# Six score products in another order, with one transfer for each bf16 part of queries or keys

## The diff under test

The parts stand in another order in the rows. Where a part has several places, these are now evenly spaced, so that a slice names them and one DMA writes them all, with its source repeated. The places of each of the three parts are these:

| | queries before | keys before | queries after | keys after |
|---|---|---|---|---|
| layers 0 and 2 | (0, 3, 5), (1, 4), (2) | (0, 1, 2), (3, 4), (5) | 3:6, 0:2, 2 | 1:4, (0, 4), 5 |
| layer 1 | (0, 2), (1, 3), (4) | (2, 3), (1, 4), (0) | the same | the same |

```diff
-    "qk_parts": (("POOL", 3.1), ("SP", 3.8), ("DMA", 2.0)), "rope": (("PE", 0.95),), "rope_mul": (("DVE", 0.7),),
-    "rope_out": (("DVE", 0.7), ("ACT", 0.7)), "rope_parts": (("POOL", 3.1), ("SP", 6.0), ("DMA", 2.0)),
+    "qk_parts": (("POOL", 3.1), ("SP", 2.0), ("DMA", 2.3)), "rope": (("PE", 0.95),), "rope_mul": (("DVE", 0.7),),
+    "rope_out": (("DVE", 0.7), ("ACT", 0.7)), "rope_parts": (("POOL", 3.1), ("SP", 3.8), ("DMA", 2.3)),
...
-            self.q_seq, self.k_seq = ((0, 2), (1, 3), (4,)), ((2, 3), (1, 4), (0,))
+            self.q_at, self.k_at = (slice(0, 3, 2), slice(1, 4, 2), slice(4, 5)), (slice(2, 4), slice(1, 5, 3), slice(0, 1))
...
-            self.q_seq, self.k_seq = ((0, 3, 5), (1, 4), (2,)), ((0, 1, 2), (3, 4), (5,))
+            self.q_at, self.k_at = (slice(3, 6), slice(0, 2), slice(2, 3)), (slice(1, 4), slice(0, 5, 4), slice(5, 6))
...
-                        for dd, r0, nr, seq in to:
-                            for m in seq[k]:
-                                e.dma_start(dd[b, m, :, tc], src[r0:r0 + nr, :]).then_inc(parts_sem[b][t], 16)
+                        for dd, r0, nr, at in to:
+                            o = dd[b, at[k], :, tc].rearrange("m p c -> p m c")
+                            e.dma_start(o, src[r0:r0 + nr, :].unsqueeze(1).broadcast_to((nr, o.shape[1], 512))).then_inc(parts_sem[b][t], 16)
```

More of the change, by code:

```diff
@@ L230, in qkv @@
         ly = LAYERS[L]
-        nq, nk = (sum(len(m) for m in x) for x in (ly.q_seq, ly.k_seq))
         yield from take("qkv")
@@ L240, in qkv @@
                 yield t1
-                cleared[s] = parts("qk", L, b, c, which, 128, (nq, nk)[which], s, t1)
+                cleared[s] = parts("qk", L, b, c, which, 128, 3, s, t1)
                 yield t
@@ L252, in qkv @@
                 yield t1
-                cleared[s] = parts("rope", L, b, c, 2, 64, nq + nk, s, t1)
+                cleared[s] = parts("rope", L, b, c, 2, 64, 6, s, t1)
                 yield t
@@ L1671, in sync @@
                     if kind == "qk_parts":
-                        to = [((QD, KD)[which], 0, 128, (ly.q_seq, ly.k_seq)[which])]
+                        to = [((QD, KD)[which], 0, 128, (ly.q_at, ly.k_at)[which])]
                         g.wait_ge(qk_cut, s.n)
                     else:
-                        to = [(RQD, 0, 32, ly.q_seq), (RKD, 32, 32, ly.k_seq)]
+                        to = [(RQD, 0, 32, ly.q_at), (RKD, 32, 32, ly.k_at)]
                         g.wait_ge(rope_cut, s.n)
                     for k, src in enumerate((sp[:, 0:512], sp[:, 512:1024], low)):
-                        for dd, r0, nr, seq in to:
-                            for m in seq[k]:
-                                e.dma_start(dd[b, m, :, tc], src[r0:r0 + nr, :]).then_inc(parts_sem[b][t], 16)
+                        for dd, r0, nr, at in to:
+                            o = dd[b, at[k], :, tc].rearrange("m p c -> p m c")
+                            e.dma_start(o, src[r0:r0 + nr, :].unsqueeze(1).broadcast_to((nr, o.shape[1], 512))).then_inc(parts_sem[b][t], 16)
                 elif kind == "spread":
@@ L1724, in build @@
                 L, b, c, which = s.a
-                ly = LAYERS[L]
-                nq, nk = (sum(len(m) for m in x) for x in (ly.q_seq, ly.k_seq))
                 key = (b, s.more["slot"])
-                running[key] = running.get(key, 0) + 16 * (nq, nk, nq + nk)[which]
+                running[key] = running.get(key, 0) + 16 * (3, 3, 6)[which]
                 for t in range(2):
```

## What the kernel has to compute

```python
qkv = x @ wi.T + bi                                  # layer 0; layer 2 without a bias
scores = jnp.einsum('bhqd,bhkd->bhqk', q, k) / jnp.sqrt(hd)
attn = jax.nn.softmax(scores, axis=-1)
o = jnp.einsum('bhqk,bhkd->bhqd', attn, v)
```

## The kernel as it stood

| | before |
|---|---|
| median of 3 runs | 2854.5 us (2845.34 to 2855.99) |
| the profiled execution | 2851.06 us |
| its span | 2849.2 us |
| PE busy | 2400.0 us, 84% |
| DVE busy | 1862.2 us, 65% |
| ACT busy | 1749.8 us, 61% |
| POOL busy | 940.1 us, 33% |
| mean granted clock of TensorE | 0.954 of full speed |
| DMA moved | 202.54 MB in 153945 packets |

### Profiler output for the unedited kernel

One profiled execution on the slowest core, in us unless ns is written; L12 is line 12 of the kernel. 1 busy time (PEld: TensorE's weight loads), 2 busy tenths in 40 slices (PEclk: granted clock), 3 DMA queues, 4 the chain that ended last, 5 costly groups with the idle time before them and its releaser, 6 DMA issues.

```text
span 2849.2 us, 43944 instructions
## 1 busy us (share of the span) xinstructions
PE 2400.0 (84%) x15830; PEld 905.9 (32%) x15830; DVE 1862.2 (65%) x2692; ACT 1749.8 (61%) x3591; POOL 940.1 (33%) x1573
## 2 busy tenths in 40 slices
PE   2489988888988999898989989978989988988934
PEld 1222222222312344453434434422223423423414
DVE  6588987787787555445445545568987687687410
ACT  1158877777766755554545545547877777777721
POOL 5063023264254236437414215104113213213222
PEclk9589999999999999999999989989999999999967
DMA  2332012212322321341231221111112312312304
GB/s 71 127 124 68 27 31 77 71 45 81 92 62 67 101 60 39 111 125 30 83 110 38 75 73 53 56 47 38 50 30 81 106 39 78 106 31 67 93 27 153
DMA packets 153945, 202.54 MB, mean 71 GB/s; under 512 B 26033, under 2 KB 105777, under 8 KB 153553
## 3 DMA queue, kind: packets, MB, share of 16 engines
q1 hardware_dynamic: 135328, 138.84, 16.3%
q0 software_dynamic: 17536, 59.58, 6.7%
q10 hardware_dynamic: 864, 1.30, 0.1%
HBM read 138.17 MB, written 57.93 MB: 69 GB/s over the span
## 4 chain that ended last, share of the span: by engine, by line
PE 31%; DVE 8%; ACT 5%; DMA 3%; SPq 3%; issue 2%; POOL 1%; ACTq 0%; POOLq 0%; DVEq 0%
PE bank L1014 10%; DVE small L1319 6%; PE unit L895 5%; PE bank L873 3%; ACT PB L1160 3%; PE bank L870 2%; PE bank L871 2%; PE bank L1077 2%; PE bank L1067 1%; SPq L1656 1%; DMA XSB<-x_sorted 1%; DMA RK<-rk_parts 1%; PE bank L968 1%; SPq L1659 1%; PE bank L1026 1%
## 5 line engine op out<-in xcount | busy, mean ns | idle before, releaser
L1319 DVE TENSOR_REDUCE small<-unit 128x1 f32<-128x1024 f32 (+7 forms) x1536 | 1587.6, 1064 | 629.9 <-PE unit L898 375.3
L1160 ACT ACTIVATE PB<-bank 128x512 f32<-128x512 f32 (+2 forms) x2816 | 1432.7, 574 | 679.3 <-PE bank L873 306.5
L895 PE MATMUL unit<-RK 61*128 61x512 bf16 (+4 forms) x2816 | 883.5, 374 | 160.7 <-DVE small L1319 108.4
L1014 PE MATMUL bank<-PB,VP 128*32 128x512 f32 (+3 forms) x5632 | 778.4, 586 | 13.6 <-ACT PB L1160 7.3
L873 PE MATMUL bank<-RK 64*128 64x512 bf16 x2048 | 677.0, 386 | 74.6 <-ACT PB L1160 41.5
L895 PEld LDWEIGHTS unit<-RK 61*128 61x128 bf16 (+1 forms) x2816 | 210.4, 95 | 609.8 <-DVE small L1319 302.3
L873 PEld LDWEIGHTS bank<-RK 64*128 64x128 bf16 x2048 | 154.5, 93 | 505.6 <-ACT PB L1160 323.9
L1542 POOL CAST small<-small 128x8 bf16<-128x8 f32 x192 | 37.2, 194 | 771.9 <-DVE small L1319 673.6
L870 PE MATMUL bank<-RK 128*128 128x512 bf16 (+3 forms) x768 | 253.8, 333 | 10.8 <-DMA RK<-nms 4.0
L871 PE MATMUL bank<-RK 128*128 128x512 bf16 (+3 forms) x768 | 253.7, 332 | 0.0
L1580 POOL DMA_INDIRECT WX<-in_experts,WI x108 | 103.7, 961 | 308.7 <-DVE XSB L1439 163.8
(11 more groups left out here) (177 smaller groups left out, 2114.0 us busy)
## 6 DMA issues: line engine op xcount, KB each, us to landing
q_parts<-SC SPq DMA_DIRECT2D x136, 128.0 KB, 1.8
k_parts<-SC SPq DMA_DIRECT2D x136, 128.0 KB, 1.8
RK<-q_parts SPq DMA_DIRECT2D x128, 96.0 KB
RK<-k_parts SPq DMA_DIRECT2D x128, 96.0 KB
RK<-rq_parts SPq DMA_DIRECT2D x48, 192.0 KB
RK<-rk_parts SPq DMA_DIRECT2D x48, 192.0 KB
XSB<-x_sorted SPq DMA_DIRECT2D x40, 192.0 KB, 4.2
y_sorted<-XSB SPq DMA_DIRECT2D x40, 192.0 KB, 2.6
```

Of the source, the lines that this page charges most:

```text
L895: p = e.matmul(unit[k // 2 - 2][:, c0:c1], slot(L, u, 0, 0, rows)[:, 128 * qt:128 * qt + 128], slot(L, u, 1, 0, rows)[:, c0:c1], start=Tru ...
L1014: p = e.matmul(bank[k][32 * j:32 * j + 32, c0:512], VP[:, 8 * (pr // 8) + kt, 9 * h:9 * h + 32], prob(L, t)[:, c0:512], start=(kt == 0), s ...
L1160: e.activation(prob(L, t)[:, c0:512], bank[k][:, c0:512], ACT.Exp, scale=LAYERS[L].scale).then_inc(bank_free[k], 1)
L1319: e.tensor_reduce(small[:, u % 4, qt:qt + 1], unit[k // 2 - 2][:, 0:128 * (qt + 1) if LAYERS[L].causal else 1024], AX.X, ALU.max, negate=T ...
```

## Forecast, written ahead of the run

TensorE and the two engines emptying its banks were taken as the bound; 1.4 to 2.8 us at layer 0's start plus 3 us later queueing, about 5 us saved, nothing for the order, gave 2849 us, range 2828 to 2870.

## Measured

The kernel now needs 0.58% less time.

The changed kernel takes 2832.19 us (median of 6 runs, 2823.65 to 2851.06) against 2854.99 us for the kernel before (6 runs). The ratio is 0.9942, 95% interval [0.9923, 0.9961]: 11 to 22 us less, in the middle about 17 us.

A forecast was written before the change was run, and what follows sets the result against it.

The forecast's parts named there:

- likeliest class: Whole kernel: time within 0.5% of the kernel before, chance 0.60.
- Where the chain runs: Whole span: TensorE, busy 84%, and the two engines emptying its banks bound it; SyncE's issuing queue has 3%.
- The saved issue time: SyncE's queue, queries and keys: 0.7 to 1.4 us saved a tile, 35 to 70 us over 48 tiles, nearly all slack.
- What of it lies on the path: Layer 0's start and later queueing: about 5 us of the saved issue time shortens the kernel.
- the start of layer 0: TensorE idle 15.96 us until first keys are fetched: one buffer reuse and the last write shorten, 1.4 to 2.8 us.
- later queueing: SyncE's queue after layer 0's start: sends and fetches behind part writes go earlier, 3 us, an estimate.
- The order: Side work between the scores everywhere: shorter assumed SyncE times move it, perhaps 10 to 15 us either way, sign unknown.
- The rival: Expert and projection steps land where TensorE waits longer for transfers: 20 us net added, 2875 us; slower by over 0.5%: 0.16.

## Review

### Why the time fell inside the predicted range but beyond the likeliest class

The main cause of the measured gain, 0.9942 of the time before, is the new order of work that two changed entries of the ordering program's cost table bring about, and to a smaller part the fewer transfers. The kernel before with the two entries alone changed took 2841.5 us against 2849.63 (ratio 0.9957). With the fewer transfers alone, in the old order, it took 2846.0 us (ratio 0.9969). The intervals of these two ratios overlap; the medians give 8.1 and 3.6 us, and compared at equal mean clock of TensorE, by a line fitted through all runs, it is 11.2 ± 1.4 and 4.0 ± 1.4 us. A third order, from costs moved 0.1 us the other way and with every transfer as before, took 2838.2 us (ratio 0.9940).

**Where the chain runs: right.** The prediction said that TensorE and the engines that empty its banks set the time and that the issuing queue has slack. The profile after has the same shares of the chain (PE 32%, DVE 8%, ACT 5%, SyncE's queue 3%). The queue still waits 465.8 us for ScalarE before its sends.

**The saved issue time: right in its bounds.** The prediction put three writes at 1.4 to 2.1 us for six at 2.79. They take 1.56 to 2.10 us at layer 0's start. A transfer to two or three places is issued about as fast as one to a single place: the median for queries went from 447 to 480 ns. The landing takes longer, a median of 2.6 us where it was 1.8, over all part writes; such a transfer also carries two or three times the bytes, and that this is the reason is not shown.

**What of it lies on the path: right in size, partly by luck.** The prediction gave 1.4 to 2.8 us to the start of layer 0, as one earlier reuse of a scratch buffer and one shorter last write, and 3 us to later queueing, 5 us in all. With the fewer transfers alone the first output came 1.7 us earlier in the trace and TensorE's wait for the first keys went from 15.96 to 14.70 us (14.47 with the whole change). The parts were others. The time from the last projection (110.24 before, 110.56 with the whole change) to the second pair of writes (115.03 and 115.06) fell by only 0.3 us. That pair's writes took 1.9 us less, 3.85 us for 5.74. The wait from their end to the first fetch behind them grew from 1.4 to 2.2 us, a longer landing that the prediction left out. The fewer transfers alone measured 4.0 ± 1.4 us at equal clock. Where in the trace the rest of those 4 us lies is not shown: after the first output no stretch gained steadily, and so the 3 us for later queueing are not borne out as such.

**The order: this is the step that failed.** The prediction said that the new order could move the time 10 to 15 us either way "with nothing in the rows that gives the sign", and so put nothing for it into the sum. The size was right (11 us at equal clock). The sign could have been suspected, which is an argument from hindsight. The trace of before holds one wait of 9.83 us in which TensorE, the bounding engine, stands before an output projection whose input was just being made, in the middle of full-clock work. That wait comes with one list of side steps that was forced into the order at once; with only this forcing put off, 2.99 us of it was left. One may expect that an order which is unlucky at such a point gets better more often than worse when it is shuffled. The row was in the waits by line (TensorE at the output projection, L1026, waited 28.4 us in 5 times), and it wasn't read as something that the order could lose. The runs agree with this, few as they are. The stretch around the stall takes 35.6 us in both kernels with the old order and 25.0 us in all three with an order in which the experts of that list end early: the whole change, its cost table alone, and a table moved by 0.1 us the other way, which took 2838.2 us (ratio 0.9940). A table moved by 0.1 us towards the truth kept the stall and gained nothing (1.0005). Thus in these runs the gain went with the order that was drawn, and not with better cost figures.

**The rival,** that the new order puts expert and projection steps where TensorE waits longer, with 2875 us, was the right mechanism with the wrong sign: the projection's wait went away.

**The number.** The predicted 2849 us is 17 us above the median of 2832.19, which lies inside the range of 2828 to 2870, 4 us above its lower end. Within 0.5% was called likeliest, with 0.60, and faster by more had 0.24. The ratio of 0.9942 [0.9923, 0.9961] lies just beyond 0.5% in the middle and partly inside at its edge. Putting a gain of half the stall, some 5 us, into the sum would have brought 2844.

**What stays open.** The attention's outputs are counted here as ScalarE copies them out, 32 for each layer and 96 in all; the stall lies between the 41st and the 42nd. It and its stretch explain 10.6 us of a trace, but the old order with only that forced run loosened took 2845.27 us against 2851.04, 4.6 us less at equal clock and by its ratio (0.9985 [0.9967, 1.0003]) not surely less at all; a wait of 3.0 us was left. The new order also gains 6.9 us between outputs 32 and 35, in all three kernels with such an order. Here is the stretch before and with the whole change (bounds, length, busy us of PE, PEld, DVE, ACT, POOL with instructions, granted clock of TensorE, DMA share, GB/s):

```profile
1019.09:1095.30 76.21, 68.82 (x483) 30.98 (x483) 49.24 (x110) 37.02 (x81) 45.56 (x65) 0.98 0.16 46
```

```profile
1018.80:1088.13 69.33, 65.24 (x470) 30.40 (x478) 48.21 (x108) 36.60 (x82) 50.64 (x70) 1.00 0.15 44
```

TensorE is idle 7.4 us in it before and 3.3 to 4.1 us in the three, and has a little less to do. From output 1 to 32 none of the three gains: the whole change takes 0.9 us more than before, the cost table alone 13.6 and the table moved the other way 10.1. Of these, 9.0 and 5.5 us lie in the one stretch from output 28 to 29, at a mean clock of 0.83 and 0.86. From output 43 to 49 the trace of the whole change gains 8.0 us (171.82 become 163.87, at a mean clock of 0.96 and 0.98), that of the cost table alone only 1.4 (170.41, at 0.95). The shares of these places were not separated by a run. The order as a whole is shown to be the cause; the share of the one stall stays open.

### What to carry to other kernels

Where a cost table or a greedy program fixes the order, a change to its figures is a change of its own: time the table alone and the rest alone, and shift the table by a trifle both ways, before a gain is credited to an idea. Before forecasting a reshuffle, look for single long waits of the bounding engine that only the order explains, because a new order can lose them: they are a reason to expect a gain, though not more than that. Fewer and larger transfers on a queue with slack are worth what the few moments bring in which an engine stands waiting for that queue, here about 4 us of 2850.

### What the runs showed of the hardware

The time of an execution goes with the mean granted clock. The kernel before took 2844.10 us at 0.956 and 2870.66 at 0.941. Which of the two drives the other is not shown by this, since a wait lowers the clock and a low clock lengthens the work. Both can be seen in one stretch. These are windows between outputs 28 and 29, first of the whole change, then of its cost table alone:

```profile
897.08:928.35 31.27, 24.92 (x159) 6.57 (x157) 27.72 (x47) 22.75 (x49) 18.23 (x25) 1.00 0.32 100
```

```profile
904.68:944.40 39.72, 30.30 (x159) 7.23 (x157) 27.80 (x47) 22.89 (x49) 19.18 (x26) 0.83 0.28 85
```

In the same order of work, 31.3 us at a clock of 1.00 became 39.7 at 0.83. It is not the clock alone: TensorE waited 3.8 us for VectorE in the second, which itself waited for a scratch buffer whose part writes, more in number there, had not landed, and 0.3 us in the first. Another 5.4 us is more busy time for the same 159 matmuls. Two whole traces should be compared with their clocks beside them: the traces of the kernel before and of the whole change have 0.954 and 0.956, which at 1.8 us for 0.001 answers for about 4 of the 27 us between them.

A wait costs clock as well as time. These windows of before lie ahead of the stall, in it, and behind it:

```profile
1275.00:1281.00 6.00, 5.85 (x44) 2.60 (x40) 2.83 (x5) 2.80 (x7) 4.84 (x6) 1.00 0.25 69
1281.00:1291.00 10.00, 0.33 (x2) 0.00 (x0) 0.89 (x1) 0.96 (x2) 4.91 (x5) 0.65 0.42 108
1291.00:1296.00 5.00, 4.84 (x27) 3.07 (x27) 2.72 (x10) 1.09 (x2) 1.37 (x2) 0.68 0.00 0
1296.00:1300.00 4.00, 3.85 (x29) 2.15 (x24) 4.00 (x7) 1.36 (x3) 0.05 (x1) 1.00 0.11 21
```

TensorE runs at its full level of 2.4 GHz, falls to a mean of 0.65 while it stands idle, still has 0.68 in the first 5 us of work behind the wait, part of them at 1.2 GHz, and is back at 1.00 after that. The eight matmuls of the projection right behind the wait took 2.08 us, and 1.05 with the whole change, where no wait lay before them. The Trainium skill, in "TensorE: Matmul & The Clock Gate", section "Part 1: The HAM clock gate", puts it as "the default state is throttled, and activity releases the throttle"; these rows agree. So the stretch with the stall lost 10.6 us to a wait of 9.8.
